# First attention: the output projection by tiles of 128 tokens, added to the residual from PSUM

**Profile.** The page is one execution under the profiler, slowest core; times in us unless marked ns, Lnnn a source line. Parts: engine busy times, 40 slices in busy tenths (PEclk is TensorE's granted clock), DMA queues, the critical chain, the costliest instruction groups (busy, mean ns, idle before and its releaser), DMA issues. The chain is left out here.

```text
span 3148.2 us, 49631 instructions
## 1 busy us (share of the span) xinstructions
PE 2610.1 (83%) x19521; PEld 1665.6 (53%) x19521; DVE 2395.2 (76%) x3191; ACT 1710.5 (54%) x1821; POOL 1507.0 (48%) x659
## 2 busy tenths in 40 slices
PE   7999999999999997689956667676766776677689
PEld 4666666666666664477742444444444444444456
DVE  6566766567565664428999999999999999999742
ACT  4343334333343332212346888888888888888720
POOL 0123322232222322103325888788888888888710
PEclk9899999999999998799977998999999989998889
DMA  3000000000000000428867897988788868887520
GB/s 136 1 20 2 20 2 20 2 21 19 2 20 2 1 2 2 153 72 206 196 162 147 158 166 141 165 158 155 134 159 155 165 124 155 159 160 139 108 71 11
DMA packets 783145, 290.31 MB, mean 92 GB/s; under 512 B 714688, under 2 KB 764480, under 8 KB 782528
## 3 DMA queue, kind: packets, MB, share of 16 engines
q1 hardware_dynamic: 782912, 287.14, 44.1%
HBM read 95.69 MB, written 20.58 MB: 37 GB/s over the span
## 5 line engine op out<-in xcount | busy, mean ns | idle before, releaser
L1696 DVE CUSTOM_DVE_ANT_0 a_sc<-a_banks,all_sq 128x1536 f32<-128x1536 f32 (+1 forms) x800 | 1278.8, 1654 | 24.3 <-PE a_banks L1742 19.6
L1632 POOL TENSOR_SCALAR a_pt<-a_pp 128x3072 bf16<-128x3072 uint8 x400 | 1091.1, 2751 | 229.8 <-DMA a_pp<-a_pi 209.6
L1650 ACT ACTIVATE a_pi<-a_sc,a_nb 128x2888 uint8<-128x2888 f32 x400 | 1076.0, 2691 | 18.1 <-DMA a_pp<-a_pi 4.4
L1742 PE MATMUL a_banks<-all_area 128*128 128x512 f16 (+1 forms) x2304 | 628.9, 384 | 383.9 <-DVE a_mx L1696 349.9
L311 POOL TENSOR_TENSOR all_big<-all_big 128x2400 f32<-128x2400 f32 x32 | 168.4, 5263 | 888.9 <-ACT all_big L683 888.9
L1779 PEld LDWEIGHTS a_banks<-a_vb,a_pt 128*128 128x128 bf16 (+1 forms) x9216 | 367.0, 97 | 212.5 <-POOL a_pt L1632 38.6
L1742 PEld LDWEIGHTS a_banks<-all_area 128*128 128x128 f16 x2304 | 166.1, 99 | 565.6 <-DVE a_mx L1696 425.4
L1779 PE MATMUL a_banks<-a_vb,a_pt 128*128 128x16 bf16 (+1 forms) x9216 | 381.1, 171 | 27.8 <-POOL a_pt L1632 27.8
L396 PE MATMUL a_banks<-a_QT,a_KT 128*128 128x400 f32 (+1 forms) x768 | 283.9, 523 | 0.7
L410 PE MATMUL a_banks<-all_big,a_V 128*128 128x400 f32 (+1 forms) x768 | 278.9, 509 | 0.0
L543 DVE SCALAR_TENSOR_TENSOR all_big<-a_banks,a_krs,a_mt 128x400 f32<-128x400 f32 (+1 forms) x384 | 241.4, 633 | 46.0 <-PE a_banks L396 34.8
(11 more groups left out here) (253 smaller groups left out, 3021.8 us busy)
## 6 DMA issues: line engine op xcount, KB each, us to landing
a_cx<-in_ctxT SPq DMA_DIRECT2D x8, 1444.0 KB, 6.0
all_area<-k_split SPq DMA_DIRECT2D x64, 180.5 KB, 3.8
a_kl<-k_split SPq DMA_DIRECT2D x16, 722.0 KB, 6.8
k_split<-kv_kT SPq DMA_DIRECT2D x44, 256.0 KB, 3.8
all_area<-in_ctxT SPq DMA_DIRECT2D x20, 512.0 KB, 4.4
m_wi<-in_wi SPq DMA_DIRECT2D x8, 1024.0 KB, 7.6
m_wo<-in_wo SPq DMA_DIRECT2D x8, 1024.0 KB, 10.3
a_pp<-a_pi SPq DMA_TRANSPOSE x400, 3.7
```

Source lines behind the costliest of these rows:

```text
L1632: pool.tensor_scalar(pt[:, g], pp[:, g].bitcast(U8).rearrange("p b (q s) -> p b s q", s=2), 1.0, 0.0, ALU.mult, ALU.add).then_inc(conv_don ...
L1650: act.activation(pi[:, g, 0:RK], sc[:, (NR * t + g) % NPAIR, :], ACT.Exp, bias=nb[:, t % 2:t % 2 + 1], scale=1.0, accum_out=sums[:, j % 3, ...
L1696: dve.tensor_tensor_reduce(sc[:, (NR * t + g) % NPAIR, UAT[s]:UAT[s] + w], flat[:, s * 3 * BANK:s * 3 * BANK + w], sq[:, column[t]:column[ ...
L1742: mm = pe.matmul(psum[:, b, 0:w], qb[:, par, g, qt * P:(qt + 1) * P], kb[:, par, at:at + w], start=True, stop=True)
```

**Old kernel.**

| what | value |
|---|---|
| time, median of 3 | 3144.88 us (3141.72 to 3148.4) |
| the profiled execution | 3149.91 us, its span 3148.2 us |
| TensorE (PE) busy | 2610.1 us, 83% of the span |
| VectorE (DVE) busy | 2395.2 us, 76% |
| ScalarE (ACT) busy | 1710.5 us, 54% |
| GpSimd (POOL) busy | 1507.0 us, 48% |
| granted TensorE clock, mean | 0.933 of full speed |
| L396 scores, PE | 768 matmuls, 283.9 us busy |
| L410 weighing of values, PE | 768 matmuls, 278.9 us busy |
| L437 output projection, PE | 256 matmuls, first at 271.7 us, last at 1256.0 us |
| DVE L600 behind PE L437 | waited 61.8 us in 8 waits |

**Computes.**

```python
x = x + tanh(g_xattn[0]) * xattn0(layernorm(x), ctx)     # 16 heads of 128, 4 key/value heads, ctx 8 x 1444 x 256
x = x + tanh(g_ffn[0])   * ffn0(layernorm(x))            # 8 experts, top 1
x = x + tanh(g_xattn[1]) * xattn1(layernorm(x), ctx)
x = x + tanh(g_ffn[1])   * ffn1(layernorm(x))
# the end of xattn0
out = einsum("bhse,bhed->bhsd", softmax(scores), v)
return out.transpose(0, 2, 1, 3).reshape(b, s, NH * HD) @ Wo
```

**Change tried.** The weighed values of a step are written over the queries that the step has used up (`QT`), heads by tokens, so that they form one array over all 800 tokens. The projection takes tiles of 128 tokens of it instead of batches of 100, each in the first step in which all its tokens are there (steps 8, 12, 16, 24 and 28). The last two tiles are projected behind the loop, into two PSUM banks, by groups of heads. VectorE multiplies each tile's result by the gate and adds it to the residual straight from PSUM; the bias through Wo is added to all seven tiles in step 0. The store to DRAM, the load in the next layer norm and its addition are gone.

```diff
             own(dve.memset(stat[:, 0:3, :], 0.0))
             if loads:
-                dve.memset((xres if x_src is not None else add)[:, NT - 1, :], 0.0).then_inc(cleared, 1)
+                dve.memset(xres[:, NT - 1, :], 0.0).then_inc(cleared, 1)
                 dve.wait_ge(cleared, 1)
...
-                if add is not None:
-                    dve.scalar_tensor_tensor(out=xres[:, at, :], in0=add[:, at, :], scalar=gate, in1=xres[:, at, :],
-                                             op0=ALU.mult, op1=ALU.add).then_inc(summed, 1)
-                    dve.wait_ge(summed, h + 1)
...
+    PROJECTED = {NKV * -(-(n + 1) * P // S): n for n in range(NT - 2)}
+    assert max(PROJECTED) < NSLOT and (NT - 2) * P > (B - 2) * S
...
-        OT = xnT[:, :, :].rearrange("p c t -> p (c t)").rearrange("p (h s) -> p h s", h=NH)
-        cst = sp.sb("cst", [S, D])
-        ores = bvw[0:S, :, :].rearrange("p g s -> p (g s)")[:, 0:D]
+        OT = QT
...
-                sync.wait_ge(wo_evac, b + 1)
-                sync.dma_start(out[b], ores).then_inc(stored, 16)
-            sync.wait_ge(stored, 16 * B)
...
-                pe.wait_ge(wo_evac, max(s - 1, 0) // NKV)
+                pe.wait_ge(wo_evac, sum(1 for at in PROJECTED if at < s))
...
-            def project_out(b):
-                pe.wait_ge(o_evac, NKV * (b + 1))
-                if b < B - 1:
-                    pe.wait_ge(k_sd, NKV * (b + 1) + 2)
+            def project_out(s):
+                n = PROJECTED[s]
+                pe.wait_ge(o_evac, s)
+                pe.wait_ge(k_sd, s + 2)
                 for h in range(NH):
-                    mm = pe.matmul(MB[0:S, 0:D], OT[:, h, :], wo[:, h, :], start=(h == 0), stop=(h == NH - 1))
+                    mm = pe.matmul(MB[:, 0:D], OT[:, h, n * P:(n + 1) * P], wo[:, h, :], start=(h == 0), stop=(h == NH - 1))
                 mm.then_inc(wo_ready, 1)
+
+            def project_last(groups):
+                for i in range(2):
+                    n = NT - 2 + i
+                    r = rows_in(n)
+                    for h in range(G * groups[0], G * (groups[-1] + 1)):
+                        mm = pe.matmul(bank[3 + i][0:r, 0:D], OT[:, h, n * P:n * P + r], wo[:, h, :],
+                                       start=(h == 0), stop=(h == NH - 1))
+                    if groups[-1] == NKV - 1:
+                        mm.then_inc(wo_ready, 1)
...
-                if s and s % NKV == 0:
-                    project_out(s // NKV - 1)
+                if s in PROJECTED:
+                    project_out(s)
+            pe.wait_ge(o_evac, NSLOT - 2)
+            project_last((0, 1))
             spread_sum(NSLOT - 1)
             weigh(NSLOT - 1, range(KC))
-            project_out(B - 1)
+            pe.wait_ge(o_evac, NSLOT - 1)
+            project_last((2,))
+            pe.wait_ge(o_evac, NSLOT)
+            project_last((3,))
...
-                if b:
-                    dve.wait_ge(wo_ready, b)
-                dve.tensor_tensor(OT[:, G * g:G * (g + 1), :].rearrange("p h q -> p (h q)"), OB[:, 0:W], rin[:, :],
-                                  ALU.mult).then_inc(o_evac, 1)
-
-            def result(b):
-                dve.wait_ge(wo_ready, b + 1)
-                if b == 0:
-                    dve.wait_ge(cst_done, 1)
-                else:
-                    dve.wait_ge(stored, 16 * b)
-                dve.tensor_tensor(ores, MB[0:S, 0:D], cst[:, :], ALU.add).then_inc(wo_evac, 1)
+                dve.tensor_tensor(OT[:, G * g:G * (g + 1), b * S:(b + 1) * S], OB[:, 0:W].rearrange("p (h q) -> p h q", h=G),
+                                  rin[:, :].rearrange("p (h q) -> p h q", h=G), ALU.mult).then_inc(o_evac, 1)
+
+            def result(i, at):
+                n, r = i, rows_in(i)
+                dve.wait_ge(wo_ready, i + 1)
+                dve.scalar_tensor_tensor(out=xres[0:r, n, :], in0=at[0:r, 0:D], scalar=gate_col[0:r, :], in1=xres[0:r, n, :],
+                                         op0=ALU.mult, op1=ALU.add).then_inc(wo_evac, 1)
...
-                    dve.tensor_copy(cst[:, :], OB[0:S, 0:D]).then_inc(cst_done, 1)
+                    dve.scalar_tensor_tensor(out=xres[:, :, :], in0=OB[:, 0:D].unsqueeze(1).to_broadcast([P, NT, D]),
+                                             scalar=gate_col, in1=xres[:, :, :], op0=ALU.mult,
+                                             op1=ALU.add).then_inc(cst_done, 1)
...
-                if s and s % NKV == 0:
-                    result(s // NKV - 1)
+                if s in PROJECTED:
+                    if s == min(PROJECTED):
+                        dve.wait_ge(cst_done, 1)
+                    result(PROJECTED[s], MB)
             outputs(NSLOT - 1)
-            result(B - 1)
+            for i in range(2):
+                result(NT - 2 + i, bank[3 + i])
```

More of the change, by code:

```diff
@@ L105, in _, with layer_norm @@
             pool.memset(ones[:, :], 1.0).then_inc(made, 1)
-def layer_norm(nc, stage, ident, xres, xnT, xrow=None, x_src=None, g_src=None, gates=None, add_src=None, gate=None,
-               ahead=None):
+def layer_norm(nc, stage, ident, xres, xnT, xrow=None, x_src=None, g_src=None, gates=None, ahead=None):
     HALVES = ((0, 4), (4, NT))
@@ L117, in layer_norm @@
         junk = sp.sb("junk", [P, 2, D])
-        add = sp.sb("add", [P, NT, D]) if add_src is not None else None
         g = sp.sb("g", [P, 4]) if g_src is not None else None
@@ L121, in layer_norm @@
         xt = [sp.ps(f"xt{i}", [P, BANK]) for i in range(4)]
-        names = ("g_in", "cleared", "summed", "dve_own", "mean_done", "squared", "var_done", "sqrted", "normed", "turned", "evac")
-        (g_in, cleared, summed, dve_own, mean_done, squared, var_done, sqrted, normed, turned, evac) = (sp.sem(n) for n in names)
+        names = ("g_in", "cleared", "dve_own", "mean_done", "squared", "var_done", "sqrted", "normed", "turned", "evac")
+        (g_in, cleared, dve_own, mean_done, squared, var_done, sqrted, normed, turned, evac) = (sp.sem(n) for n in names)
         x_in = [sp.sem(f"x_in{i}") for i in range(3)]
         block = ctx.enter_context(nc.Block())
-        loads = x_src is not None or add_src is not None
+        loads = x_src is not None
         @block.sync
@@ L130, in _ @@
             if loads:
[L131 to L134, removed]
+                full, rest = token_tiles(x_src)
+                sync.dma_start(xres[:, 0:4, :], full[:, 0:4, :]).then_inc(x_in[0], 16)
+                sync.dma_start(xres[:, 4:NT - 1, :], full[:, 4:NT - 1, :]).then_inc(x_in[1], 16)
                 sync.wait_ge(cleared, 1)
-                sync.dma_start(to[0:TR, NT - 1, :], rest).then_inc(x_in[2], 16)
+                sync.dma_start(xres[0:TR, NT - 1, :], rest).then_inc(x_in[2], 16)
             if g is not None:
@@ L209, with attention0 @@
 SOFT = float(HD) ** -0.5
-def attention0(nc, ident, ones, xnT, big, wq_in, bq_in, ctxT, maskT, Wk, bkT, Wv, bvT, Wo, qn_w, kn_w, out):
+def attention0(nc, ident, ones, xres, gate_col, xnT, big, wq_in, bq_in, ctxT, maskT, Wk, bkT, Wv, bvT, Wo, qn_w, kn_w):
     G = NH // NKV
@@ L230, in attention0 @@
         bv = sp.sb("bv", [P, NKV])
-        bvw = sp.sb("bvw", [P, NKV, S])
+        bvw = sp.sb("bvw", [P, NKV, P])
         qkn = sp.sb("qkn", [P, 3])
@@ L262, in attention0 @@
         OB, MB = bank[6], bank[7]
-        names = ("w_in", "wo_in", "bias_in", "mask_in", "stored", "set_up", "own",
+        names = ("w_in", "wo_in", "bias_in", "mask_in", "set_up", "own",
                  "q_ready", "q_evac", "q_squared", "q_var", "q_sd", "q_rs", "q_norm", "q_turned", "q_done", "cst_ready", "cst_done",
@@ L267, in attention0 @@
                  "sum_own", "sum_done", "tree_own", "sum_spread", "sum_copied", "inverted", "pv_done", "o_evac", "wo_ready", "wo_evac")
-        (w_in, wo_in, bias_in, mask_in, stored, set_up, own_,
+        (w_in, wo_in, bias_in, mask_in, set_up, own_,
          q_ready, q_evac, q_squared, q_var, q_sd, q_rs, q_norm, q_turned, q_done, cst_ready, cst_done,
@@ L454, in constant @@
                 for h in range(NH):
-                    mm = pe.matmul(OB[0:S, 0:D], bvw[:, h // G, :], wo[:, h, :], start=(h == 0), stop=(h == NH - 1))
+                    mm = pe.matmul(OB[:, 0:D], bvw[:, h // G, :], wo[:, h, :], start=(h == 0), stop=(h == NH - 1))
                 mm.then_inc(cst_ready, 1)
@@ L488, in weights_ready @@
                 own(dve.tensor_scalar(qkn[:, 2:3], qkn[:, 0:1], qkn[:, 1:2], SOFT, ALU.mult, ALU.mult))
-                dve.tensor_copy(bvw[:, :, :], bv[:, :].unsqueeze(2).to_broadcast([P, NKV, S])).then_inc(set_up, 1)
+                dve.tensor_copy(bvw[:, :, :], bv[:, :].unsqueeze(2).to_broadcast([P, NKV, P])).then_inc(set_up, 1)
             def shift_queries(n):
@@ L1838, in dram @@
         return nc.dram_tensor(name, shape, dt, kind="Internal").ap()
-    add0 = dram("add_0", (T, D))
     q_dram = dram("q_int", (H1, 2 * HD1, T), F16)
@@ L1858, in build_program @@
```

(6 more changed lines are left out.)

**Predicted.** The prediction took TensorE to bound the first attention. Its terms, 16 us for fewer projections, 0.5 for earlier matmuls and 7.5 for the transfers, summed to 24 us, so 3121 us, 8 times in 10 between 3112 and 3132 us.

**After the run.** Change in run time: -0.74%.

The kernel after takes 3124.07 us (median of 4 runs, 3117.59 to 3125.68), the kernel before beside it 3146.61 us. The ratio is 0.9926, 95% interval 0.9914 to 0.9938: 23.3 us faster, by the interval 19.5 to 27.1 us. The profiled execution took 3124.51 us, its span is 3122.8 us, 25.4 us under the span before.

What follows compares the result with a forecast made beforehand.

Steps and rivals of the forecast that it cites:

- the highest price of a projection: First attention's loop: upper value for each projection that leaves it, 9.5 us, from steps of 43.25 against 33.74 us.
- what stays at the end: Between the attention's last addition and the layer norm's first reduction: about 1 us expected without the transfers.
- TensorE bounds the loop: First attention: in a stretch without a projection TensorE is busy 33.56 of 33.74 us, VectorE only 22.68 us.
- Two projections fewer: First attention's loop: five sixteen-head projections instead of seven, 7.2 to 9.5 us each, in sum about 16 us.
- the row of 43.25 us: Profile of the kernel before: a step with a projection, clock 0.92, set against 33.74 us without one at 0.95.
- 128 stationary columns for 100 cost nothing: Projection matmuls: more stationary columns leave each matmul's 256 moving columns as they are, so no price was given.
- Half of the last two tiles' heads cost nothing: Attention's end: eight heads' matmuls for both last tiles run while TensorE waits for the last step's sums, at no cost.
- the other half starts before the last values are evacuated: Behind the last weighing: the first eight of sixteen matmuls needn't wait for the last evacuation, about 0.5 us off.
- The round trip: Attention's end to layer norm's reduction: store, barrier, load and addition take 8.6 us, about 1 us without transfers, 7.5 off.
- The constant added to all tiles in the first step: Step 0: one addition to seven tiles, about 2.3 us on VectorE, which evacuates no values there; no cost.
- The other side: Loop: wider strided VectorE accesses and clock dips stretch 24 projection-free steps 1.3 us each, 31 us, to 3152; slower 0.02.

**Why the prediction was right.**

The forecast was 3121 us, between 3112 and 3132, faster with a chance of 0.93; the kernel takes 3124.07 us. The main cause of the measured outcome is that the loop of the first attention, in which TensorE is nearly always busy, holds five output projections of sixteen heads instead of seven: it went from 1095.34 to 1078.39 us. With two projections alone put back, their results unread, it took 1095.55 us again and the kernel gave back 16.1 of its 23.3 us. The second cause is the round trip through DRAM at the attention's end, 7.00 us in the traces. The forecast's mechanism held; two of its sizes were off (the highest price of a projection, and what stays at the end), and that the loop gave about 16 us was partly luck, as the second point shows.

- **TensorE bounds the loop.** Right. At full clock a step without a projection has TensorE busy 32.27 of 32.59 us, VectorE 22.79 us. VectorE's busy time did not fall (704.04 and 705.28 us), and the loop became shorter all the same. It is not the bound in every microsecond: in a full-clock step with a projection (40.36 us) it waited 1.3 us for ScalarE.
- **Two projections fewer, 7.2 to 9.5 us each, about 16 us.** Right in sum: 16.95 us between the traces of the whole loop. The two steps that lost their projection show its direct price: 40.36 to 32.59 us at full clock, 7.8 us, and 40.62 to 33.78 us at clocks of 0.96 and 0.95, 6.8 us, under the lower edge. Together they are 14.6 us, and the same 14.6 us came back with the two projections. The upper edge of 9.5 us was too high: the row of 43.25 us ends 0.6 us behind the end of its step, which took 42.66 us, and its clock was 0.92 against 0.95 in the step beside it. The sum of about 16 us thus held some of the clock's cost. The rest of the 16.95 us lies in the other 29 steps, which took 1014.36 us before and 1012.02 us after, but 1015.7 us with the round trip put back and 1015.6 us with the first eight heads placed late, with the same matmuls in them. The whole loop took 1082.02 and 1081.95 us in these two kernels, so the two projections are worth 13.4 to 17 us by these traces.
- **128 stationary columns for 100 cost nothing.** Right. Sixteen matmuls against 256 moving columns took 7.15 us with 100 stationary columns and 7.19 us with eight of 128 and eight of 32. The weight load grew from 167 to 190 ns (medians of a record) beside matmul records of 379 ns, and the steps do not show it: one with a projection at full clock took 40.37 us with 100 columns and 40.38 us with 128. This is also why seven tiles are cheaper than eight batches, though the last tile has 32 tokens only: its records take as long as a full tile's. The Trainium skill, page "TensorE: Matmul & The Clock Gate", section "Step-by-step: what each phase is for", describes a matmul as a stream of one moving column per cycle; that stationary columns add no time agrees with these two durations. The rate is another here: 7.15 us for sixteen f32 matmuls of 256 columns are 0.45 us each, by our estimate from this row about four cycles of 2.4 GHz a column.
- **Half of the last two tiles' heads cost nothing, as they run while TensorE waits for the last sums; the other half starts before the last values are evacuated, 0.5 us off.** Right. The end of the attention, from the last sums to the end of the last addition, took 19.02 us against 19.49. With the first eight heads' matmuls moved behind the last weighing it took 26.37 us, 7.35 us more, while the sums came no sooner.
- **The round trip (store, barrier, load, addition), 8.6 us down to about 1 us.** The mechanism was right, and the term slightly mis-sized: 1.62 us stay, so it gave 7.00 us and not 7.5. Of 8.62 us before, 3.48 us were the store and the barrier (1.52 us of barrier remain), 3.83 us the load and 1.3 us the addition. With the round trip alone put back, the stretch took 8.34 us. The Trainium skill, page "DMA: Bandwidth & Descriptors", section "Anatomy of one DMA", gives each transfer a fixed cost of about 2.0 us, most of it the receipt of the write; its rows are of transfers that GpSimd issues, and this store is issued by SyncE. The trace agrees in size: ahead of the barrier, the store of 100 KB added 1.96 us (3.48 less 1.52).
- **The constant added to all tiles in the first step, 2.3 us, hidden.** Right. It took 2.08 us of VectorE, and step 0 took 33.72 us in both kernels.
- **The other side, steps without a projection stretched by 1.3 us each through strided accesses and shifted clock dips, 31 us in all.** It did not come. The scaling of the values into strided places takes 0.57 us, as before, and the steps without a projection keep 32.6 us at full clock and about 33.75 us at 0.95. The forecast counted 24 such steps, as in the old loop; the new one has 26.

The sum by the terms was 24 us, the traces differ by 25.4 us, the timed medians by 22.5 us and the ratio gives 23.3 us. Of the traces' difference 0.84 us lies ahead of the attention's first maximum, where the change does nothing; the three experiments' kernels had their first maximum at 119.1 to 119.3 us, so it is the variation of the start. What lies behind the first load of the next block took 1870.2 us before and after, and 1866.6 to 1867.1 us in the three experiments, whose change lies ahead of it; no run here shows why. Left open is how much of the 2 us or so between these figures is the clock's pattern and how much the spread of the runs.

**What to carry to other kernels.**

Where TensorE is the bound, count matmul passes before rows: here a pass cost the same for 32, 100 and 128 stationary columns, so regroup the stationary side until its 128 columns are full, even across batches, if the data can stay in place for it. Price one pass by two steps of the same kind at the same granted clock, one with it and one without, cut at the same mark, and at more than one clock: here it was 7.8 us at 1.00 and 6.8 us near 0.95. At the seam between two stages look for what the seam itself costs (a store, a barrier, a load, one addition): nothing overlapped it here, and what was taken out came back in full (7.00 of 8.62 us; the barrier stayed); and put independent matmuls ahead of the last serial chain, where the engine waits for another engine anyway.

**What the runs showed that was not expected.**

The granted clock of TensorE fell even where TensorE was nearly always busy. Steps of the same 141 to 142 records took 32.6 us at clock 1.00, about 33.75 us at 0.95 and 35.3 us at 0.90. In the row of a step at 0.95 TensorE is busy 33.60 of 33.78 us, so no long idle time preceded the fall within it. Cut finer, the new kernel's step from 254.66 to 288.44 shows a clock of 1.00 up to 267, with TensorE busy 12.16 of these 12.34 us, then 0.71, 0.50, 0.50 and 0.59 in the four microseconds that follow, and 1.00 again for the rest, with TensorE busy all of the time. The Trainium skill, page "TensorE: Matmul & The Clock Gate", section "What's actually happening", knows two levels of the clock, 1.2 and 2.4 GHz, with the lower one after idle time; the trace agrees on the levels, 0.50 and 1.00 of full speed, but ahead of the fall it shows a busy TensorE and not an idle one. Which steps are hit differs between the traces, even between two kernels whose loops are the same instructions in the same order, and the loop differed by 3.6 us with it. That is half of what the whole round trip was worth, so a difference of this size between two traces should be cut into stretches before it is put down to a change. No run here tested what brings the clock down.
